# A graph layer over a dense 8192 x 8192 adjacency: 128 fixed steps of 2 MB, features on ScalarE and VectorE, first bits packed on TensorE

## The diff under test

The stages and their loops give way to 128 steps written out, one for each group of 2 MB, and `BLOCKS_AT` says which kept group is used in which step, at most one a step. A group is one DMA of 2 MB into a ring of three slots (it was two of 1 MB into four). The check reads a whole group, writes its result, which nobody reads, to a byte tile of its own and not over the data, and no longer waits for ScalarE's conversion. The statistics are taken in two halves; ScalarE scales four of each group's eight feature tiles and VectorE four, and VectorE makes the low parts that GpSimd made. In row blocks 0 to 3 the bits are packed on TensorE, by eight matmuls of a group with scaled unit matrices, and stored as bytes by ScalarE; from row block 4 on VectorE folds as before. The first round has two PSUM banks and the direct sums have two.

```diff
-TPC = 4
+TPC = 8
-SLOTS = 4
+SLOTS = 3
+SCALAR_ROWS = 4
+PE_PACKED = 4
+EARLY = 8
+LEFT = 3
+READY_AT = 4
+def is_direct(d, g):
+    return g < d // 2
...
+def block_steps():
+    waiting, at = [], [[] for _ in range(STEPS)]
+    for c in range(STEPS):
+        d, p = divmod(c, CH)
+        if p == READY_AT and d and d % 2 == 0:
+            waiting += [(row, d // 2 - 1) for row in range(d)]
+        if waiting and not (d >= RB - 2 and len(waiting) <= LEFT):
+            at[c].append(waiting.pop(0))
+    return at, waiting
...
         def _(sp):
+            for c in range(STEPS):
+                d, p = divmod(c, CH)
+                if c >= SLOTS:
+                    sp.wait_ge(f8_made, 2 * (c - SLOTS + 1))
+                    sp.wait_ge(chunk_checked, c - SLOTS + 1)
+                sp.dma_start(ring[:, c % SLOTS, :], adj[d, ORDER[d][p]]).then_inc(chunk_loaded[c % SLOTS], 16)
...
         def _(sc):
+            def rows_and_high(g):
+                sc.wait_ge(ln_scales, g // (CH // 2) + 1)
+                for t in range(g * TPC, g * TPC + SCALAR_ROWS):
+                    last = nc.scalar.activation(x_stage[:, t, :], x_stage[:, t, :], ACT.Relu,
+                                                bias=ln_n[:, t:t + 1], scale=ln_r[:, t:t + 1])
+                last.then_inc(scalar_rows, 1)
...
+                nc.scalar.activation(h_hi[:, s, :], x_stage[:, s, :], ACT.Relu).then_inc(h_high, 1)
+            def to_f8(c):
+                if c >= F8_SLOTS:
+                    sc.wait_ge(step_used, c - F8_SLOTS + 1)
+                    at_least(sc, folded_once, folds_before(c - F8_SLOTS + 1))
+                sc.wait_ge(chunk_loaded[c % SLOTS], 16 * (c // SLOTS + 1))
+                for half in range(2):
+                    s = slice(half * HALF, (half + 1) * HALF)
+                    nc.scalar.activation(f8ring[:, c % F8_SLOTS, s], ring[:, c % SLOTS, s], ACT.Copy,
+                                         scale=ONE8, saturate=False).then_inc(f8_made, 1)
+            def store_bits(c):
+                d, p = divmod(c, CH)
+                sc.wait_ge(step_used, c + 1)
+                nc.scalar.activation(packed[:, PLACE[d, ORDER[d][p]], :].bitcast(u8), bank_bits[:, :],
+                                     ACT.Copy).then_inc(bits_packed, 1)
...
         def _(po):
-            def scale_rows(part_of, i, scaled):
-                for t in range(i * LN_T, (i + 1) * LN_T):
-                    row = part_of[:, t, :]
-                    last = nc.gpsimd.tensor_scalar(row, row, ln_r[:, t:t + 1], ln_n[:, t:t + 1],
-                                                   ALU.mult, ALU.add)
...
         def _(ve):
+            def low_part(g):
+                ve.wait_ge(h_high, g + 1)
+                s = slice(g * TPC, (g + 1) * TPC)
+                nc.vector.scalar_tensor_tensor(out=h_lo[:, s, :], in0=x_stage[:, s, :], scalar=0.0,
+                                               in1=h_hi[:, s, :], op0=ALU.max, op1=ALU.subtract)\
+                  .then_inc(h_ready, 1)
-            def check(rb, c):
-                ve.wait_ge(f8_made, rb * CH + (c + 1))
+            def check(c):
+                at_least(ve, chunk_checked, c)
+                ve.wait_ge(chunk_loaded[c % SLOTS], 16 * (c // SLOTS + 1))
                 word = ring[:, c % SLOTS, :]
-                nc.vector.scalar_tensor_tensor(out=word, in0=word, scalar=1.0, in1=word,
+                nc.vector.scalar_tensor_tensor(out=unread[:, :], in0=word, scalar=1.0, in1=word,
                                                op0=ALU.is_equal, op1=ALU.not_equal,
-                                               accum_out=strays[:, bass.ds(rb * CH + c, 1)])\
-                  .then_inc(chunk_checked, 1)
+                                               accum_out=strays[:, c:c + 1]).then_inc(chunk_checked, 1)
...
+            for c in range(STEPS):
+                d, p = divmod(c, CH)
+                if c + 2 < CH:
+                    scale_rows(c + 2)
+                for b in range(MID):
+                    if STEP_OF[b] + 2 == c and not starts_acc(b):
+                        add_sum(b)
+                for b in range(MID):
+                    if STEP_OF[b] == c:
+                        unpack(b)
+                if d and p == neigh_at(d) + 2:
+                    bias_x1(d - 1)
+                if d and p == neigh_at(d) + 3:
+                    low_x1(d - 1)
+                if c - 1 in DVE_STEPS:
+                    pack_2(c - 1)
+                check(c)
+                if c + 1 < CH:
+                    low_part(c + 1)
+                if c - 1 in DVE_STEPS:
+                    pack_3(c - 1)
+                if c in DVE_STEPS:
+                    pack_1(c)
...
         def _(pe):
+            def pack_bits(c):
+                pe.wait_ge(bits_made, 1)
+                at_least(pe, bits_packed, pe_packs_before(c))
+                for t in range(TPC):
+                    last = nc.tensor.matmul(bank_bits[:, :], bit_weights[:, t, :], f8_tile(c, t),
+                                            start=t == 0, stop=t == TPC - 1)
+                return last
+            for c in range(STEPS):
+                d, p = divmod(c, CH)
+                last = first_round(c)
+                if is_direct(d, ORDER[d][p]):
+                    if p == CH - 1:
+                        last.then_inc(first_summed, 1)
+                    last = second_round(c)
+                elif c in PE_STEPS:
+                    last = pack_bits(c)
+                last.then_inc(step_used, 1)
...
+                for b in range(MID):
+                    if STEP_OF[b] == c:
+                        bank_free(b)
+                        block_matmuls(b, bank_unit[b % UNIT_BANKS], True, True)
```

More of the change, by code:

```diff
@@ L64 @@
[L64 to L96, removed]
+LN_HALF = KT // 2
@@ new lines @@
+ORDER = [order(d) for d in range(RB)]
+def block_steps():
[7 more added lines that the diff above has]
+    return at, waiting
+BLOCKS_AT, LEFT_BLOCKS = block_steps()
+BLOCKS = [block for at in BLOCKS_AT for block in at]
@@ new lines, with starts_acc @@
+STEP_OF = [c for c, at in enumerate(BLOCKS_AT) for _ in at]
+MID = len(BLOCKS)
+TAIL_ROWS = [row for row, _ in LEFT_BLOCKS]
+TAIL_ROWS += [row for row in range(RB) if row not in TAIL_ROWS]
+TAIL_GROUPS = [[g for row, g in LEFT_BLOCKS if row == d] + [CH - 1] for d in TAIL_ROWS]
+TAIL = [(t, 0) for t, gs in enumerate(TAIL_GROUPS) if len(gs) > 1]
+TAIL += [(t, len(gs) - 1) for t, gs in enumerate(TAIL_GROUPS)]
+BLOCKS += [(TAIL_ROWS[t], TAIL_GROUPS[t][i]) for t, i in TAIL]
+def starts_acc(b):
+    return BLOCKS[b][1] == 0 and BLOCKS[b][0] < 2
@@ new lines, with places @@
+ADDS_BEFORE = [sum(not starts_acc(i) for i in range(b)) for b in range(MID + 1)]
+STARTS_BEFORE = [sum(starts_acc(i) for i in range(b)) for b in range(MID + 1)]
+PACKED_STEPS = [c for c in range(STEPS) if not is_direct(c // CH, ORDER[c // CH][c % CH])]
+PE_STEPS = [c for c in PACKED_STEPS if c < PE_PACKED * CH]
+DVE_STEPS = [c for c in PACKED_STEPS if c >= PE_PACKED * CH]
+def places():
+    freed = {}
+    place, before = {}, {}
+    free, made = [], 0
+    last_step = {block: c for block, c in zip(BLOCKS, STEP_OF)}
+    for c in PACKED_STEPS:
+        for block, used in list(last_step.items()):
+            if used + 2 <= c and block in place and block not in freed:
+                freed[block] = True
+                free.append(block)
+        d, p = divmod(c, CH)
+        block = (d, ORDER[d][p])
+        if free:
+            old = free.pop(0)
+            place[block], before[block] = place[old], old
+        else:
+            place[block] = made
+            made += 1
+    return place, made, before
@@ L99, in graph_block, with folds_before, pe_packs_before, direct_steps @@
+PLACE, PLACES, PLACE_BEFORE = places()
+def folds_before(c):
+    return sum(s < c for s in DVE_STEPS)
+def pe_packs_before(c):
+    return sum(s < c for s in PE_STEPS)
+def direct_steps(d):
+    return [d * CH + p for p in range(CH) if is_direct(d, ORDER[d][p])]
 def graph_block(nc, x, adj, w, b, out):
     f32, f16, f8 = mybir.dt.float32, mybir.dt.float16, mybir.dt.float8e4
-    u32 = mybir.dt.uint32
+    u32, u8 = mybir.dt.uint32, mybir.dt.uint8
     ALU = mybir.AluOpType
@@ L154, in graph_block @@
         g_act = act_t[0]
[L156 removed]
+        bank_first = [pb(f"bank_first{i}") for i in range(2)]
         bank_z = pb("bank_z")
[L158 to L159 removed]
+        bank_direct = [pb(f"bank_direct{i}") for i in range(2)]
+        bank_unit = [pb(f"bank_unit{i}") for i in range(UNIT_BANKS)]
+        bank_bits = bank_unit[2]
         x_loaded = [sem(f"x_loaded{i}") for i in range(X_LOADS)]
@@ L210, in graph_block @@
         g_h_ready = sem("g_h_ready")
-        g_chunk_loaded = [sem(f"g_chunk_loaded{i}") for i in range(SLOTS)]
+        g_chunk_loaded = [sem(f"g_chunk_loaded{i}") for i in range(G_SLOTS)]
         g_chunk_used = sem("g_chunk_used")
@@ L232, in as_tiles, with neigh_at @@
```

(158 more changed lines are left out.)

565 lines of the change are left out of this document (227 added, 338 removed).

## What the kernel has to compute

```python
h = jnp.maximum(_layernorm(x, axis=-1), 0.0)          # x: 8192 x 128 f32
neigh1 = adj @ h                                      # adj: 8192 x 8192 f32, entries 0 or 1
x1 = jax.nn.swish(neigh1 @ W + b)                     # W: 128 x 128
neigh2 = adj @ x1
return x + jax.nn.swish(neigh2 @ W + b)
```

## Baseline

| | before |
|---|---|
| median of three runs | 1066.63 us |
| profiled execution, span | 1064.1 us |
| TensorE (PE) busy, matmul records | 941.4 us (88%), 4354 |
| VectorE (DVE) busy | 827.5 us (78%) |
| ScalarE (ACT) busy | 549.2 us (52%) |
| GpSimd (POOL) busy | 157.4 us (15%) |

### Profiler output for the unedited kernel

How to read it: one execution, slowest core, us unless ns; L and a number is a source line. 1 busy time by engine, 2 the same in 40 slices (tenths; PEclk the granted TensorE clock), 3 DMA queues, 4 the chain that set the end, 5 groups by cost and what they waited for, 6 DMA issues and landing times.

```text
span 1064.1 us, 13949 instructions
## 1 busy us (share of the span) xinstructions
PE 941.4 (88%) x4354; PEld 433.6 (41%) x4354; DVE 827.5 (78%) x1280; ACT 549.2 (52%) x355; POOL 157.4 (15%) x108
## 2 busy tenths in 40 slices
PE   0255868797989899999999999999999999999997
PEld 0112323343434444444444444444444444445554
DVE  7577899999999999997979696958948395135543
ACT  1646665777676767665666665536545172000000
POOL 2999102010110102010101010202010020100000
PEclk9877989899999999999999999999999999999999
DMA  8555799999898898988888787875939476000011
GB/s 335 222 197 197 274 360 352 355 340 372 331 346 349 342 367 326 366 340 313 329 305 343 289 352 287 334 289 200 402 113 379 168 280 272 1 20 30 30 39 41
DMA packets 40220, 281.71 MB, mean 265 GB/s; under 512 B 4464, under 2 KB 4720, under 8 KB 6768
## 3 DMA queue, kind: packets, MB, share of 16 engines
q1 hardware_dynamic: 40176, 281.17, 68.8%
HBM read 276.96 MB, written 4.19 MB: 264 GB/s over the span
## 4 chain that ended last, share of the span: by engine, by line
PE 61%; DMA 12%; DVE 8%; POOL 8%; issue 6%; ACT 5%; DVEq 0%; SPq 0%; ACTq 0%
PE bank_first L725 23%; PE bank_sum L718 21%; PE bank_sum L733 15%; DMA adj_ring<-adj_dram 11%; POOL acc L425 6%; ACT f_ring L366 4%; DVE adj_ring L499 4%; PE bank_z L710 1%; POOL h_parts L433 1%; DVE unpacked L478 1%; DVE folded L505 1%; PE bank_first L710 1%; DVE folded_twice L505 1%; DVE packed L505 0%; DMA acc<-x_dram 0%
## 5 line engine op out<-in xcount | busy, mean ns | idle before, releaser
L499 DVE SCALAR_TENSOR_TENSOR adj_ring<-adj_ring 128x2048 f32<-128x2048 f32 x256 | 591.0, 2322 | 119.4 <-ACT f_ring L366 117.8
L725 PE MATMUL bank_first<-f_ring,h_parts 128*128 128x512 fp8e4 x2048 | 539.0, 391 | 115.3 <-POOL h_parts L433 69.3
L366 ACT ACTIVATE f_ring<-adj_ring 128x2048 fp8e4<-128x2048 f32 x256 | 484.9, 1908 | 213.6 <-DMA adj_ring<-adj_dram 193.2
L725 PEld LDWEIGHTS bank_first<-f_ring,h_parts 128*128 128x128 f16 x2048 | 202.0, 100 | 379.9 <-issue 164.9
L733 PE MATMUL bank_sum<-f_ring,x_parts 128*128 128x512 fp8e4 x896 | 257.3, 379 | 0.0
L718 PE MATMUL bank_sum<-unpacked,x_parts 128*128 128x512 fp8e4 x1152 | 256.5, 379 | 0.0
L718 PEld LDWEIGHTS bank_sum<-unpacked,x_parts 128*128 128x128 f16 x1152 | 112.7, 98 | 132.6
L440 POOL TENSOR_SCALAR neigh<-neigh 128x512 f32<-128x512 f32 x16 | 41.2, 2573 | 747.4 <-ACT x_parts L342 747.4
L733 PEld LDWEIGHTS bank_sum<-f_ring,x_parts 128*128 128x128 f16 x896 | 87.6, 98 | 105.8
L541 DVE TENSOR_SCALAR unpacked<-packed 128x128 uint32 (+3 forms) x368 | 71.4, 267 | 53.4 <-PE bank_sum L718 53.2
L393 ACT ACTIVATE f_ring<-f_ring 128x512 f32<-128x512 f32 x16 | 10.1, 630 | 122.0 <-DVE f_ring L558 122.0
(11 more groups left out here) (42 smaller groups left out, 172.9 us busy)
## 6 DMA issues: line engine op xcount, KB each, us to landing
adj_ring<-adj_dram SPq DMA_DIRECT2D x256, 1024.0 KB, 5.0
acc<-x_dram SPq DMA_DIRECT2D x4, 1024.0 KB, 7.8
adj_ring<-x_dram SPq DMA_DIRECT2D x1, 4096.0 KB, 12.2
out_dram<-adj_ring SPq DMA_DIRECT2D x16, 256.0 KB, 2.0
w_sb<-w_dram SPq DMA_DIRECT2D x1, 64.0 KB, 18.2
b_sb<-b_dram SPq DMA_DIRECT2D x1, 64.0 KB, 18.6
```

Of the source, the lines that this page charges most:

```text
L366: nc.scalar.activation(f8ring[:, p % F8_SLOTS, half * CHUNK:(half + 1) * CHUNK], ring[:, c % SLOTS, :], ACT.Copy, scale=ONE8, saturate=Fal ...
L499: nc.vector.scalar_tensor_tensor(out=word, in0=word, scalar=1.0, in1=word, op0=ALU.is_equal, op1=ALU.not_equal, accum_out=strays[:, bass.d ...
L725: last = nc.tensor.matmul(bank_first[:, :], part[:, g * GT + t, :], f8_tile(p % F8_SLOTS, t), start=p == 0 and t == 0 and part is h_hi, st ...
```

## On the chip

New time over old: 0.9633, so faster.

The kernel takes 1027.65 us (median of 4 runs, 1026.42 to 1028.62), against 1066.79 us before. The ratio is 0.9633, with a 95% interval of 0.9617 to 0.965. The profiled execution has a span of 1024.6 us, against 1064.1 us.

A forecast was written before the change was run, and what follows sets the result against it. TensorE was taken as the limit: row block 7 ends at 438 us, the remaining 2834 records take 599 us and the last result 4 us, 1041 us in all; 1042 us was predicted, range 1024 to 1063 us.

The forecast's parts named there:

- TensorE's records done when it becomes the limit are what counts: Whole run: of TensorE's 4354 matmul records 1520 are done by 438 us; the other 2834 take 599 us.
- Row block 0 ends at about 85 us, 6.8 us a step: Start: with features made on ScalarE and VectorE, row block 0 ends at about 85 us, about 6.8 us a step.
- Row blocks 1 to 3 are paced by the DMA, 5.7 us a step at best: Row block 1 adds 46 us; blocks 2 and 3, paced by the DMA at 352 GB/s, 97 us, ending at 228 us.
- VectorE sets the pace in row blocks 4 to 7, 104 and 106 us: Row blocks 4 to 7: VectorE's checks, folds and unpackings take near 104 and 106 us, ending at 438 us.
- The packing's matmuls lie where TensorE waits anyway: Bit packing on TensorE: its 240 matmuls, 51 us, fall where TensorE waits anyway.
- The way to the slower side: Last 64 steps: TensorE waits 0.5 us in each and the start gains half, giving 1085 us; slower had chance 0.11.

## Review

### Why the prediction was right in direction and range, and short in size

The forecast was 1042 us, 1024 to 1063 us, faster. Measured were 1027.65 us, a gain of 39.1 us (ratio 0.9633) where 24.6 us had been forecast.

**The main cause.** The features h left GpSimd, and that made about 27 of the 39 us. With this part alone put into the kernel before, it took 1040.3 us against 1067.3 us; with it alone taken out of the kernel after, it took 1055.6 us against 1027.65 us. On GpSimd eight row scalings and a low part took 7.9 and 2.1 us in a quiet stretch and 13.6 us for the rows alone where VectorE ran checks beside them, so TensorE waited 69.3 us and row block 0 ended at 111.1 us. On ScalarE and VectorE a group takes 6.7 us, and row block 0 ends at 75.1 us. The parts don't simply add up: in the kernel after with the first bits folded on VectorE the same move is worth 18.3 us (1054.3 to 1036.0 us).

**"TensorE's records done when it becomes the limit are what counts": right, but the date and the count were off, in opposite directions.** From 500 us on both kernels do 473 records in 100 us, and a lead is kept: 36.0 us behind row block 0, 39.5 us at the end of the span. The forecast had row block 7 end at 438 us, with 1520 of the 4354 records done (those of the packing left out), 112 of them of the small product with W. It ended at 407.2 us, 31 us earlier, with 1448 done, as only 56 records of the small product lie there: seven products of eight. The rest then took 617 us, where 603 us had been forecast, as 72 records more were left (15 us). The two errors cancel in part, and the total is off by less than half of the first; that is luck.

**"Row block 0 ends at about 85 us, 6.8 us a step": right mechanism, 10 us too late.** The forecast named no start, but seven steps of 6.8 us and the last group's 3.5 us of matmuls leave about 34 us for it, near the 34.8 us of the kernel before. The first matmul comes at 26.1 us. In the kernel before it waits for statistics in one piece and, behind them, for sixteen rows and a low part on GpSimd. Without either of the two it is early: 27.2 us with statistics in one piece and the rows moved, 26.1 us with statistics in halves and the rows on GpSimd. The step is 6.7 us. VectorE's work in it, check, four rows and low part, takes 6.5 us (the terms that the forecast names for it add up to 6.45 and not 6.8), and ScalarE's a little more: two conversions, four rows, high part and storing of bits, as its timeline in the kernel after shows.

```profile
59.63 1.64 ACT L335 ACTIVATE acc<-acc,unpacked 128x128 f32<-128x128 f32 x4
61.30 1.06 ACT L341 ACTIVATE h_parts<-acc 128x1024 f16<-128x1024 f32 x1
62.26 0.58 ACT L356 ACTIVATE packed<-bank_unit 128x512 uint8<-128x512 f32 x1
62.74 3.70 ACT L350 ACTIVATE f_ring<-adj_ring 128x2048 fp8e4<-128x2048 f32 x2
66.34 1.64 ACT L335 ACTIVATE acc<-acc,unpacked 128x128 f32<-128x128 f32 x4
```

**"Row blocks 1 to 3 are paced by the DMA, 5.7 us a step at best": wrong mechanism, near in time by luck.** The 5.7 us came from 352 GB/s at a DMA share of 0.95, and that was no ceiling: the kernel after moved 386 GB/s at 0.96 between 112 and 160 us. The size of a transfer isn't the reason, as with 1 MB transfers it moved 385 GB/s and took 1027.3 us. TensorE sets the pace: with 24 matmuls or more a step it was busy 136.2 of the 138.0 us of these row blocks. They took 5.75 us a step, where 143 us or 6.0 us a step had been forecast.

**"VectorE sets the pace in row blocks 4 to 7, 104 and 106 us": over-sized, and not alone.** They took 94.8 and 99.3 us, 194 in place of 210 us. The three folds of a group take 1.41 us and not 1.6 us: the mean in the old trace held single folds of up to 3.4 us beside GpSimd's work, while the median of the first fold was 684 ns there and is 691 ns now. The eight shifts of an unpacking take 1.17 us and not 1.8 us, as they overlap; the forecast had multiplied a mean duration by a count. For 22 groups and 10 unpackings that is 11 of the 16 us. The other 5 us were not measured by themselves; part of them may be that VectorE, which is busy only 82% in row blocks 1 to 3, comes into these row blocks some steps ahead. VectorE and TensorE were both busy 96% of this stretch, so a faster VectorE alone could have brought at most 8 us there.

**"The packing's matmuls lie where TensorE waits anyway": right in row block 0, wrong behind it.** In row blocks 1 to 3 TensorE hardly waits, and the packing's 176 matmuls there took 41.6 us of its time. With the first bits folded on VectorE instead, the kernel took 1036.0 us, 8.4 us more, although TensorE had 240 matmuls less to do. But that loss stands at the end of row block 0 already (84.1 against 75.1 us), and row blocks 1 to 3 took as long (136.3 against 138.0 us). So what the packing on TensorE brings, it brings in row block 0, where VectorE would need some 7.9 us a step with the folds (an estimate, 6.5 + 1.41 us); no run has the packing there alone.

**The way to the slower side** (additions two steps behind, unpackings behind a check that can't be split, 0.5 us of wait in each late step) did not come. TensorE waited once for an unpacking, 1.3 us, and was busy 100% from 500 to 900 us.

**What stays open.** With features on GpSimd and the first bits on VectorE, the rest of the change still takes 12 us off (1054.3 against 1066.6 us). Half of it, 5.8 us, is there at the end of row block 0, where the first matmul comes at 26.3 and not at 34.8 us. The other half was not separated: the trace of before shows 19.2 us in which TensorE waits for the copy of its single first-round bank, a wait that is not in the list of the kernel after with its two banks, and 117.8 us in which checks wait for conversions, but no run took either alone. Statistics in halves, undone alone in the kernel after, are worth 3 to 4 us there; that is a share of the 39 us and not of these 12, as features were elsewhere in that run.

### What to carry to other kernels

Where a kernel ends in a long stretch in which one engine is full, a microsecond saved at its start is a microsecond at its end, and the start is the place to look first: which engine makes the first operand, and is it the slowest one that could? An engine that reads 15% busy over the whole span can still set the time, if its work lies where everything waits. Before a duration or a date is taken over from the old trace for the new kernel, ask what stretched it there: a date can belong to the very engine that the change removes, and a mean can hold the contention that it ends. And when a total comes out near, its dates on the way are still to be compared: here one that was 31 us late and a count that was 15 us short hid each other in part.

### What the runs showed of the hardware that wasn't expected

GpSimd and VectorE stop each other, for whole instructions. In the kernel after with the features on GpSimd, one row scaling has a median of 452 ns and a longest of 4717 ns, and eight of them took 20.25 us between 23.3 and 43.6 us. In that time VectorE ran these checks, whose two inputs are both in SBUF:

```profile
25.07 4.41 DVE L510 SCALAR_TENSOR_TENSOR unread<-adj_ring 128x4096 uint8<-128x4096 f32 x1
...
29.53 4.55 DVE L510 SCALAR_TENSOR_TENSOR unread<-adj_ring 128x4096 uint8<-128x4096 f32 x1
...
34.12 4.55 DVE L510 SCALAR_TENSOR_TENSOR unread<-adj_ring 128x4096 uint8<-128x4096 f32 x1
...
38.71 4.55 DVE L510 SCALAR_TENSOR_TENSOR unread<-adj_ring 128x4096 uint8<-128x4096 f32 x1
...
43.30 6.65 DVE L510 SCALAR_TENSOR_TENSOR unread<-adj_ring 128x4096 uint8<-128x4096 f32 x1
```

About one scaling got through for each check. The last check took 6.65 us in place of 4.42 us, and the low part that GpSimd ran from 43.55 us on took 2.12 us, which is nearly the difference. By the Trainium skill, "SBUF — State Buffer", section "Who interferes with whom", a VectorE instruction with two SBUF inputs contends with a GpSimd instruction that reads SBUF, and whoever issues first has the shared ports for the whole instruction while the other is blocked. The trace agrees, with 0.45 us against 4.7 us for one scaling. ScalarE's conversions took 1.89 to 1.91 us in the whole of this kernel.

TensorE's granted clock follows how it is fed. While row block 0 waited for GpSimd, from 50 to 100 us of the kernel before, it was 0.71 of the upper of its two levels (2.4 GHz; the lower is 1.2 GHz); with the first bits folded on VectorE it was 0.91 between 100 and 200 us at 82% busy; in the kernel after it was 1.00 in both stretches, at 93% and 99% busy.
